# Summing two batches of the second layer inside the experts' last tiles, and joining three stages into one block

## The edit

- POOL, once it has split the last expert's weights, loads the x1 rows of batches 0 and 1 into `staging`, waits until the used tiles are stored (their number is read from `ends`), gathers the expert rows of the two batches into a free part of `expert_w["w1"]`, scales them (four `tensor_scalar` of 128x256 a batch) and adds them (two `tensor_tensor` of 128x512 a batch). `RAMP` is 2: batch 2 is summed as the later ones are (ACT scales, POOL adds), and its k is split and its norm applied by POOL. DVE's `combine` is gone.
- `staging` (4 buffers) and `slot_y` (2) become the first six of the eight `x_in` buffers, which exist from the start of the program (`rows_ring`).
- Routing and experts are no blocks of their own: their engine programs are kept (`Stage`) and run inside the block of the second attention. Where the boundaries were, an engine waits for what it needs: DVE's `route_w` and, on PE, the last eviction of the projections, then later all `y_ready` and all of POOL's steps. Loads and gathers that need all tiles stored wait for that alone.
- The store of `slot_y` moves from ACT to SP.
- The fills of `k_stack` and the clears of `q_stack` are spread over the first rounds, with an early `Exp` of one column between the first two.
- So that the gathers in the last tiles read no row that was never written, SP copies 256 rows of x from DRAM to DRAM into each of the seven last tiles of `slots_out`, one in each of seven rounds of the first attention.

```diff
@@ first_attention, SP
+                if has(b - 3) and b - 3 < SPARE_TILES:
+                    sp.wait_ge(const_loaded, 32)
+                    sp.dma_start(tiled(dram["slots_out"], SLOT_TILES - SPARE_TILES + b - 3), tiled(dram["x"], b - 3)).then_inc(const_loaded, 16)
@@ second_attention
-    RAMP = 3
+    RAMP = EARLY_ROWS          # 2
-        x_in = several(8, sb, "x_in", [P, QT, DIM])
+        x_in = rows_ring + several(8 - SHARED, sb, "x_in", [P, QT, DIM])
@@ second_attention, each engine's program begins with
+            slots.on_sync(sp)
+            slots.computed(sp)
@@ second_attention, SP
+                if STAGES <= a < SHARED:
+                    slots.all_stored(sp)
-                if has(b + 5):
+                if has(b + 5) and b + 5 >= RAMP:
                     load_x(b + 5)
@@ second_attention, POOL
+                    if e == RAMP:
+                        slots.all_stored(pool)
-                for s in range(TOP):
-                    for q in range(QT):
-                        gather(b + 6, s, q)
+                if RAMP <= b + 4 + RAMP < RAMP + 2:
+                    for s in range(TOP):
+                        for q in range(QT):
+                            gather(b + 4 + RAMP, s, q)
@@ second_attention, ACT
-            for u in range(4):
+            def clear_k(u):
...
+            clear_k(0)
+            nc.scalar.activation(neg_rows[0][:, 0, 0:1], neg_half[0:HEADS, 0:1], ACT.Exp)
+            clear_k(1)
@@ second_attention, DVE
-                            if b + 4 < RAMP:
-                                combine(b + 4)
                             ln_stats(b + 4)
@@ experts, SP
+                if has(o.t):
+                    sp.wait_ge(y_ready, (o.t + 1) * ST)
+                    sp.dma_start(tiled(dram["slots_out"], o.t), y[o.u][:]).then_inc(y_stored[o.u], 16)
@@ experts, POOL
+            def sum_rows(e):
+                nonlocal n_step
+                pool.wait_ge(gathered[e % 2], (tiles_of(e % 2) * ST + (e // 2 + 1) * TOP * QT) * 16)
+                for s in range(TOP):
+                    for q in range(QT):
+                        t, row = e * QT + q, rows[e][:, q, s, :]
+                        nc.gpsimd.tensor_scalar(row, row, const["route_w"][:, s, t:t + 1], None, ALU.mult).then_inc(pool_step, 1)
+                    n_step += QT
+                    pool.wait_ge(pool_step, n_step)
+                    nc.gpsimd.tensor_tensor(staging[e][:], staging[e][:], rows[e][:, :, s, :], ALU.add).then_inc(pool_step, 1)
+                    n_step += 1
+                    pool.wait_ge(pool_step, n_step)
...
+            used = pool.value_load(const["ends"][0:1, EXPERTS - 1:EXPERTS], min_val=EXPERTS, max_val=SLOT_TILES)
+            pool.wait_ge(y_stored[0], ((used + 1) >> 1) * 16)
+            pool.wait_ge(y_stored[1], (used >> 1) * 16)
+            alone(pool)
+            gather_expert_rows(0)
+            gather_expert_rows(1)
...
+            sum_rows(0)
+            sum_rows(1)
@@ experts
+        def computed(eng):
+            eng.wait_ge(y_ready, SLOT_TILES * ST)
+            eng.wait_ge(pool_step, EXPERTS - 1 + EARLY_ROWS * TOP * (QT + 1))
```

More of the change, by code:

```diff
@@ L59 @@
 CHOSEN = TILES - 6
+EARLY_ROWS = 2
 TO_SLOTS, TO_BLOCK = 2.0 ** 31, 2.0 ** 30 + P
@@ new lines, in gather_expert_rows, with tiles_of @@
+            def gather_expert_rows(e):
+                for s in range(TOP):
+                    for q in range(QT):
+                        t = e * QT + q
+                        pool.indirect_dma_start(
+                            out=rows[e][:, q, s, :], out_offset=None, in_=dram["slots_out"],
+                            in_offset=bass.IndirectOffsetOnAxis(ap=const["slot"][:, s, t:t + 1], axis=0)).then_inc(gathered[e % 2], 16)
+            def tiles_of(u):
+                return len(range(EARLY_TILES + u, SLOT_TILES, 2))
@@ L2387, in build @@
         }
+        rows_ring = [sb(f"rows{k}", [P, QT, DIM]) for k in range(SHARED)]
         constants(nc, const)
@@ L2426, in build @@
             }
-            hidden, y = mb("hidden", [P, FC, SLOT_ROWS]), [mb(f"slot_y{u}", [P, ST, DIM]) for u in range(2)]
+            hidden, y = mb("hidden", [P, FC, SLOT_ROWS]), rows_ring[STAGES:]
             kv_late = {
```

139 lines of the change are left out of this document (91 added, 48 removed).

## The program it belongs to

```python
x = x + cross_attention_0(layernorm(x), ctx, ctx)             # 16 heads of 16
x = x + mixture_of_experts(layernorm(x))                      # 8 experts, hidden 1024, top 2 of 8 per token
x = x + cross_attention_1(ctx, layernorm(x), w_q, w_kv, w_out, b_out)
x = x + quantized_ffn(layernorm(x))                           # relu, hidden 1024, fp8 products
```

## Where the time went without the edit

| | |
|---|---|
| time, median of 3 runs (lowest to highest) | 1235.74 us (1234.43 to 1238.45) |
| the profiled execution | 1234.87 us, span of its core 1233.0 us |
| granted clock of PE over the span | 0.972 of full |
| busy share of the span | PE 91%, DVE 75%, ACT 60%, POOL 47% |
| first attention and routing | 0 to 320 us |
| experts | 320 to 797 us |
| second attention and FFN | 797 to 1233 us |

### Its profile

How to read it: one execution, slowest core, us unless ns; L and a number is a source line. 1 busy time by engine, 2 the same in 40 slices (tenths; PEclk the granted TensorE clock), 3 DMA queues, 4 the chain that set the end, 5 groups by cost and what they waited for, 6 DMA issues and landing times. The chain is left out here.

```text
span 1233.0 us, 26759 instructions
## 1 busy us (share of the span) xinstructions
PE 1122.7 (91%) x9622; PEld 921.0 (75%) x9623; DVE 927.2 (75%) x1325; ACT 736.4 (60%) x976; POOL 582.7 (47%) x583
## 2 busy tenths in 40 slices
PE   2899999989799999999999999637899999999997
PEld 2566666669789999999999999635666666668886
DVE  7899999669488877888878877468888888743332
ACT  3587778856455645545555565324788787764443
POOL 1478786434577685832020000068888786101222
PEclk9999999989899999999999999957999999999999
DMA  5576766459854556543131110155666665502220
GB/s 203 182 240 230 250 222 222 156 182 348 295 168 137 174 175 204 138 135 119 35 118 44 42 51 26 56 188 193 218 212 223 206 221 179 172 27 76 70 69 35
DMA packets 120342, 192.35 MB, mean 156 GB/s; under 512 B 12096, under 2 KB 64064, under 8 KB 120128
## 3 DMA queue, kind: packets, MB, share of 16 engines
q1 hardware_dynamic: 93552, 137.04, 32.6%
q0 software_dynamic: 12496, 38.81, 10.2%
q10 hardware_dynamic: 14208, 15.35, 3.7%
HBM read 91.01 MB, written 49.28 MB: 114 GB/s over the span
## 5 line engine op out<-in xcount | busy, mean ns | idle before, releaser
L2249 PE MATMUL y_ps<-e_w,hiddenT_hi 128*128 x624 | 225.1, 403 | 3.7 <-DVE slot_y L2365 3.7
L2289 ACT ACTIVATE hidden<-hidden 128x1024 f32<-128x1024 f32 x78 | 82.8, 1061 | 189.2 <-DVE hidden L2326 184.9
L2232 PE MATMUL h_ps<-kvT_hi,tile_w_hi 128*128 128x256 f32 x624 | 178.0, 285 | 3.0 <-DVE kvT_lo L2348 3.0
L2232 PE MATMUL h_ps<-kvT_lo,tile_w_hi 128*128 128x256 f32 x624 | 177.7, 285 | 0.0
L2232 PE MATMUL h_ps<-kvT_hi,tile_w_lo 128*128 128x256 f32 x624 | 177.6, 285 | 0.0
L1586 DVE TENSOR_REDUCE neg_max<-big 128x4 fp32r<-128x1024 f32 x128 | 154.5, 1221 | 29.8 <-PE big L1332 24.5
L2250 PE MATMUL y_ps<-e_w,hiddenT_lo 128*128 x624 | 175.2, 281 | 0.0
L691 DVE TENSOR_REDUCE neg_max<-big 128x4 fp32r<-128x1024 f32 x128 | 155.1, 1217 | 20.4 <-PE big L442 19.1
L601 ACT ACTIVATE probs<-big 128x1024 f32<-128x1024 f32 x128 | 130.7, 1023 | 46.3 <-PE big L453 46.1
L1492 ACT ACTIVATE probs<-big 128x1024 f32<-128x1024 f32 x128 | 130.8, 1024 | 41.5 <-PE big L1343 38.6
L2354 DVE TENSOR_TENSOR hiddenT_lo<-hidden,hiddenT_hi 128x1024 fp32r<-128x1024 f32 x78 | 104.0, 1375 | 58.2 <-ACT hiddenT_hi L2300 53.8
(11 more groups left out here) (268 smaller groups left out, 2553.8 us busy)
## 6 DMA issues: line engine op xcount, KB each, us to landing
q_stack<-q_cut SPq DMA_DIRECT2D x96, 256.0 KB, 2.6
k_stack<-k_cut SPq DMA_DIRECT2D x72, 256.0 KB, 2.5
e_w<-in_L_ffn_w POOLq DMA_DIRECT2D x10, 1024.0 KB, 6.2
slots_out<-slot_y ACTq DMA_DIRECT2D x39, 256.0 KB
slots_in<-staging POOLq DMA_DIRECT2D x37, 256.0 KB
slot_x<-slots_in SPq DMA_DIRECT2D x37, 256.0 KB
vals<-in_v_wide SPq DMA_DIRECT2D x16, 512.0 KB, 4.7
vals<-v_wide SPq DMA_DIRECT2D x16, 512.0 KB, 5.1
```

What stands on the lines that cost most here:

```text
L2232: last = nc.tensor.matmul(h_ps[k][:, f % HF, :], w1[w][b.u][:, c, f * P:(f + 1) * P], xT[a][b.u][:, c, :], start=(n == 0), stop=(n == 3 * ...
L2249: nc.tensor.matmul(y_ps[q][:].rearrange("p s d -> p (s d)"), hT[0][o.u][:, f, rows], both, start=(f == 0), stop=False)
L2289: nc.scalar.activation(half(hidden, k), half(hidden, k), ACT.Gelu).then_inc(gelu_done, 1)
```

## Expected

PE was taken to bound the experts, DVE the ramp, and PE nothing between stages. Gains of 5.2 (first boundary), 10.7 (to first row maxima) and 2.4 (to scores), less 0.4 for copies, gave 17.9: 1217.0 us, range 1212 to 1225.

## Timing with the edit

The kernel now needs 1.0% less time.

The changed kernel takes 1223.6 us (median of 4 runs, 1221.61 to 1227.51) against 1236.45 us of the kernel before on the same chip (4 runs, 1234.43 to 1238.45). The ratio is 0.990 with a 95% interval of 0.987 to 0.993. On a second chip (e10) it was 0.9905 (0.9888 to 0.9922). The forecast was 1217.0 us with a range of 1212 to 1225: the sign and the range held, and the size did not. The profiled executions took 1234.87 and 1221.61, which is 13.3 us gained where 17.9 were forecast.

A forecast was written before the change was run, and what follows sets the result against it.

The forecast's parts named there:

- The bound and the cover: Experts' last tiles: PE is the bound, and three unused tiles, 763.80 to 794.52, cover POOL's gathers and sums.
- a late POOL: First rival, experts' end: POOL's sums end at 798.5 and hold every engine; 1221 us; first three rivals together 0.30.
- a ramp that hangs on batch 2: Second attention's start: batch 2's sum comes after DVE asks for it; 1221.5 us; first three rivals together 0.30.
- R: Moment the engines may enter the second attention: 797.13 before, forecast 795.9, ends 794.6 and 798.5.
- From R to the first `row_max`: Start of the second attention: first row maxima at R + 16.5, or 812.4 against 823.12, a gain of 10.7 us.
- From there to the scores: Ramp from first row maxima to first scores: DVE, the bound, loses work on batch 2; gain 2.4 us, ends 0 and 3.1.
- The first boundary: Routing to experts: wait of 2.9, clock 2.3 and weight split 0 give a gain of 5.2 us, from 0.9 to 7.
- The clock: Experts' first tiles: PE's granted clock no longer falls, a gain of 2.3 us, ends 0 and 2.8.
- The weight split: Experts' first tiles: POOL's split of the second expert's weights falls on other DVE steps; 0, ends -2 and +2.
- The copies: First attention: seven DRAM to DRAM copies on SP, mostly hidden by its wait for ACT, cost 0.4 us, ends 0 and 2.8.
- The slower rival: First attention: copies ahead of the row of maxima in the DMA queue lengthen seven rounds; 1260 us; slower has chance 0.04.
- the third: Rival, experts' first tiles: clock falls as before or weight split lands worse; 1219.3 to 1221.3; first three rivals together 0.30.

The follow-up runs named there:

- e10: The changed kernel run once more with nothing edited, on a second chip: 1223.94 us, ratio 0.9905 against the kernel before.
- e4: Changed kernel, but POOL waits for the stores of all 39 tiles instead of the used ones before gathering: 1251.04 us (one run).
- e8: Changed kernel with the store of `slots_out` moved from SP back to the end of ACT's body: 1230.55 us (one run).
- e5: Changed kernel with the ramp's fills reordered: one ACT clearing before `normT_hi` of batch 0 instead of two, the others and DVE's clears later: 1223.82 us.
- e1: Changed kernel with the routing ending in a block boundary again, its stores and biases awaited there: 1226.84 us.
- e12: Changed kernel with both block boundaries back, after the routing and after the experts: 1227.84 us (one run).
- e6: Changed kernel with 12 and 15 extra matmuls, results unused, in PE's idle time of tiles 0 and 1: 1224.38 us.
- e3: Changed kernel with POOL's split of each expert's second weights cut into four pieces of 512 columns: 1218.72 us.
- e7: Changed kernel with the second expert's weights loaded behind tile 2's rows, the third's two tiles later: 1222.07 us.
- e2: Changed kernel with the experts ending in a block boundary again, the last store awaited there: 1224.01 us.

## Afterwards

### Why the prediction was right, and where not

**The bound and the cover: right.** PE is busy 17.00 of 17.00 us in the last tiles with POOL at work beside it. POOL's gathers begin at 766.00, 28.1 us ahead of the last `slot_y` where the forecast had 28.5, and its sums end before the last `slot_y`. DVE's statistics of batch 2 (816.82) come after POOL's sum of it (812.02 + 2.69) and wait for nothing. The rivals of a late POOL and of a ramp that hangs on batch 2 fall; e4 and e8 show how the first would have looked.

**R: right in its place, 1.3 us too late.** I took POOL's scaling at 1.23 us, the price of a `tensor_scalar` with two operations. With one it measured 0.92 (1.83 for two). POOL's whole path took 25.9 us where I had 28.6: the eight scalings 2.5 less, the gathers 1.1 less (10.9 for 12) and the waits between steps 1.0 less, against 1.9 more where a scaling waited for DVE. (The 28.7 us of cover in the first rival are 28.5 by the forecast's own terms, 794.52 less 766.) The lock cost PE 0.3 us in the last tile (1.9 us idle before its last product instead of 1.6), inside the 1.3 that I had allowed.

**From R to the first `row_max`: 16.5 forecast, 17.2 measured** (17.6 in e10). `normT_hi` at R + 6.1 and the stacking of q at R + 11.9 are as forecast (6.2 and 11.8); the transfer of q and what follows took the rest. e5 adds that ACT's second fill stood in the way of `normT_hi`: without it R + 5.5.

**From there to the scores: 2.4 us forecast, 3.4 and 2.7 measured.** The "34 us after R" in the list of signs is an error of arithmetic: the sum's own terms give 16.5 + 23.9 - 2.4 = 38.0, and 37.7 was measured.

**The first boundary: the step that failed.** Forecast 5.2 us, measured -0.6 up to the last `slot_y` (476.59 to 477.19). The direction of the split's term was seen, its size was not, and no term stood for what ACT waits for. Of its three terms:
- The wait, 2.9: right. The first turn comes 0.09 us behind ACT instead of 3.00, and without the join (e1, e12) it is 3.00 and 2.99 again.
- The clock, 2.3: right in size, and worth nothing in the end. The first gap was 10.40 us before and is 9.57 and 8.04 in the two profiles, so 0.8 and 2.4 us came back. PE's idle times were those of the forecast (0.73 and 1.57 us), and the clock fell in one profile and held in the other. But the fourth turn came at the same distance in both, and e6 kept the clock and gained nothing. I had priced it as if PE's pace set the turns; what sets the fourth is ACT's cut and the split.
- The weight split, put at 0 with ends of -2 and +2: the excess rose by 3.1 us, and with what the clock gave back 4.0 and 5.5 us went against the change, beyond my end. The tiles begin 2.9 us earlier, but what ACT's cut waits for does not come earlier. The second expert's weights landed 15.3 and 16.8 us behind routing's end in the changed kernel's two profiles, and 11.8 and 12.0 with the boundary back (e1, e12); tile 2's rows landed at 16.3 and 17.3, against 17.3 in both. The split falls on both `tile_w_lo` of tile 2 (e3, e7). Against a kernel with the boundary and the rest of the change (e1), the excess is no larger: the boundary only moves the loss to later splits, and five gaps are too long instead of the two of before. Why later splits fall worse than before the change stays open; with the store on ACT (e8) the tiles are no faster.

The lock that the Trainium skill describes ("SBUF — State Buffer", Who interferes with whom) is held for a whole instruction, and who issues first decides who waits. The trace agrees in both directions: a `tile_w_lo` of DVE took 4.50 us instead of 1.22 beside POOL's 5.5 us subtraction, two `hiddenT_lo` 8.63 instead of 2.36 beside the cast and the subtraction (e7), POOL 3.73 instead of 1.83 beside DVE, and with the split in quarters no DVE step was held up by more than 1.2.

**The copies: 0.4 us forecast, nothing that can be told.** Routing's end lies between 316.87 and 319.68 in the profiles with the copies and at 317.93 without. The answer to the earlier trace rows, first the copies among the DMA issues from 60 to 220 us (size, median us to landing), then SP's wait for the row of maxima there (total, times, longest):

```profile
slots_out<-in_x SPq DMA_DIRECT2D x7, 256.0 KB, 3.2
```

```profile
SPq L329 <- ACT neg_rows L643: 32.7, 12, 4.3
```

A copy lands in 3.2 us, and the wait that was to hide its issue shrank from 35.2 to 32.7 us. From 61 to 240 us, through the rounds with copies and behind them, the row of maxima is issued within 0.16 us of its time before. The slower rival falls.

**The end of the program: no term of the forecast.** From the last output's issue to the end of the span it is 6.6 us in all profiles where the second boundary is gone, 4.8 and 4.9 where it is back (e2, e12), and 5.5 before. That the join of the second boundary makes the 6.6 out of 4.8 is shown by e2 and e12; why it does, and why the kernel before has 5.5, is open. The output's store lands in 2.9 us in all of them, and the last step of the chain behind it is POOL's queue at the block's end.

In sum, measured less forecast by the table: first boundary and tiles +5.8, behind the scores +0.9, the program's end +1.1, against -0.6 up to the first `row_max`, -1.0 up to the scores, and -1.4 up to routing's end (0.4 of it the copies; the rest is scatter, e10 has +0.2). That is +4.8, the difference between the 17.9 us of the forecast and the 13.1 between the spans. Of the rivals the third (the clock falls, or the split lands worse) is the one that came, and with 1223.6 us beyond its own 1219.3 to 1221.3. The range held in part by luck: terms that came out 3.0 us better stood against a miss of 5.8, and 1.0 of them is scatter up to routing's end.

### What to carry to other kernels

Removing a wait moves all that stands behind it, transfers and off-path engines too: before pricing the lead, look at which load the stage's first work needs, with what it will now share the DMA engines, and what an engine waits for ahead of it in its own queue, here a load that ACT issues for a later expert. A long instruction on POOL that reads what DVE also reads is worth cutting: four pieces took 4.7 us out of the tiles, with no cost that the time shows, and together with the later load all 7.8. Fills in a ramp belong behind the first step that the next engine waits for: with all of them in front the first `row_max` came 2.6 to 3.0 us later.

### What was not expected of the hardware

- POOL's `tensor_scalar` of 128x256 took 0.92 us with one operation and 1.23 with two.
- After the same idle stretches of PE (0.7 and 1.6 us) the granted clock fell in one execution of the changed kernel and held in the other (first gap between turns 9.57 or 8.04 us). After 1.9 us ahead of the last product it fell in e6, e7 and e12 and held in both profiles of the changed kernel.
- The end of the program took 4.8 us with and 6.6 us without a boundary that stood 420 us earlier, all else equal (e12 against e1).
